# Two chained 3x3 convolutions on TensorE: float32 products on sixteen 32x32 parts of the array in place of split float16 operands on four 64x64 parts

## The edit

- The products take the float32 operands as they are. A job has four turns, of 4, 2, 2 and 1 taps; a tap is four products on 32x32 parts, and four turns of different jobs can run side by side on the sixteen parts. The halves, the scaling of the weights and the powers of two that guarded their range go away.
- VectorE normalises: for the second convolution in place in the image, in one instruction for each piece; for the first into a buffer whose edges it clears. ScalarE keeps the evictions and small copies.
- All eight images have a buffer of their own in SBUF (five before), and so have the small tiles, so that waits for a buffer go away.
- For image 0 the deviation is worked out on VectorE, with only the power on GpSimd.
- The planner has new durations and derives priorities from latest start times.

The core of the diff:

```diff
-TAPS = (4, 2)
+SETS = 4
+TAPS = (4, 2, 2, 1)
...
-COLUMN, ROUND, REST, DRAIN, HOP = 5 / 12, 5.7, 400.0, 300.0, 100.0
+COLUMN, ROUND, REST, DRAIN, HOP = 20 / 12, 5.0, 400.0, 300.0, 100.0
...
-def steps_of(delta):
-    return [(hl, tap) for hl in PRODUCTS for tap in range(TAPS[delta])]
...
+def tap_time(job):
+    return columns(job) * COLUMN + ROUND
...
-        xs = [sb(f"x_{p}", [P, SIDE, SIDE]) for p in range(XB)]
-        hi1, lo1 = two("hi1", [P, SIDE, SIDE], F16), two("lo1", [P, SIDE, SIDE], F16)
-        hl0 = two("hl0", [P, 2, REG + 1, REG + 1], F16)
-        d0 = sb("d0", [P, REG, REG])
+        xs = [sb(f"x_{n}", [P, SIDE, SIDE]) for n in range(images)]
+        op0 = [sb(f"op0_{p}", [P, REG + 1, REG + 1]) for p in range(2)]
...
+            def normalise0(n, p):
...
+                done(nc.vector.tensor_scalar(to[:, r0:r0 + rows, 0:REG], xs[n][:, SRC + r0:SRC + r0 + rows, SRC:SIDE],
+                                             neg_mean[0][n][:, 0:1], rstd[0][n][:, 0:1], ALU.add, ALU.mult))
...
+            def normalise1(n, p):
                 r0, rows = pieces_of(n)[p]
...
+                area = xs[n][:, r0:r0 + rows, :]
+                dve.wait_ge(centred[1], n + 1)
+                dve.wait_ge(rstd_ready[1], n + 1)
+                nc.vector.tensor_scalar(area, area, neg_mean[1][n][:, 0:1], rstd[1][n][:, 0:1], ALU.add,
+                                        ALU.mult).then_inc(op1_ready, 1)
...
             def group_sums(kind, n):
                 pe.wait_ge(moments[kind], n + 1)
                 pe.wait_ge(group_in, 16)
-                sums_free()
-                sums_written.append(("sums", kind, n))
-                ins = nc.tensor.matmul(psg[:, 2 * kind:2 * kind + 2], group[:], mvs[kind][n % 2][:], start=True, stop=True)
-                if kind:
-                    ins = nc.tensor.matmul(psg[:, 4:5], ones[:], mvs[kind][n % 2][:, 1:2], start=True, stop=True)
-                ins.then_inc(sums[kind], 1)
...
+                nc.tensor.matmul(psg[:, 2 * kind:2 * kind + 2], group[:], mvs[kind][n][:], start=True,
+                                 stop=True).then_inc(sums[kind], 1)
...
             def product(turn, k):
...
-                for j in range(2):
+                for j in range(4):
                     c = j ^ job.shift
                     a = c ^ delta
-                    lanes = slice(H * a, H * a + H)
-                    dy, dx = (c if delta else tap // 2), tap % 2
-                    col = (2 * dy + dx) * P + H * c
+                    lanes = slice(Q * a, Q * a + Q)
+                    dy = c // 2 if across_y else (k // (1 if across_x else 2))
+                    dx = c % 2 if across_x else k % 2
+                    col = (2 * dy + dx) * P + Q * c
...
-                    mm = nc.tensor.matmul(acc[H * j:H * j + H, turn.bank, 0:rows * cols].rearrange("p (y x) -> p y x", x=cols),
-                                          w[lanes, col:col + H], rhs[lanes, y:y + rows, dx:dx + cols],
-                                          start=turn.nth == 0 and k == 0, stop=turn.nth == 1 and k + 1 == len(turn_steps))
-                    if k + 1 == len(turn_steps):
+                    mm = nc.tensor.matmul(acc[Q * j:Q * j + Q, turn.bank, 0:rows * cols].rearrange("p (y x) -> p y x", x=cols),
+                                          weights, rhs[lanes, y:y + rows, dx:dx + cols],
+                                          start=turn.nth == 0 and k == 0, stop=turn.nth == SETS - 1 and k + 1 == TAPS[delta])
+                    if k + 1 == TAPS[delta]:
                         mm.then_inc(turned[turn.bank], 1)
```

More of the change, by code:

```diff
@@ L39 @@
 CH1 = OUT // L1_ROWS
-FINE = [(0, 9)] + [(9 + 8 * k, 8) for k in range(7)]
+FINE = [(0, 9), (9, 8), (17, 8), (25, 8), (33, 16), (49, 16)]
 COARSE = [(0, 17)] + [(17 + 16 * k, 16) for k in range(3)]
@@ new lines, in tap_time, with latest_starts @@
+def tap_time(job):
+    return columns(job) * COLUMN + ROUND
+def latest_starts(items, operands, due, end):
+    users = {}
+    for name, sources in [*[(name, item[3]) for name, item in items.items()], *operands.items()]:
+        for source in set(sources):
+            users.setdefault(source, []).append(name)
+    missing = {name: len(users.get(name, [])) for name in [*items, *operands]}
+    bound = {name: end for name in missing}
+    bound.update(due)
+    ranked = sorted(due, key=due.get)
+    for (_, n, conv, part), later in zip(ranked, ranked[BANKS - 2:]):
+        bound["evict" if conv else "add", n, part] = due[later]
+    front = {}
+    ready = [name for name in missing if not missing[name]]
+    while ready:
+        name = ready.pop()
+        if name in items:
+            on, time, image, sources = items[name]
+            front[name] = bound[name] - time * STRETCH[min(image, 2)] - 2000.0 * (on == "dma")
+        else:
+            sources = operands[name]
+            front[name] = min(bound[name] - 2000.0, due.get(name, end))
+        for source in set(sources):
+            bound[source] = min(bound[source], front[name] - MARGIN)
+            missing[source] -= 1
+            if not missing[source]:
+                ready.append(source)
+    for name, (_, _, image, _) in items.items():
+        if name[0] == "load":
+            front[name] = min(front["load", name[1], q] for q in range(len(PIECES)) if q >= name[2])
+    return {name: front[name] - 1000.0 * ((0.0, *SOONER)[image] if image < 3 else 0.0)
+            for name, (_, _, image, _) in items.items()}
@@ L137, in work_order, with item, after @@
+def work_order(images):
+    items = {}
+    def item(image, name, on, time, *sources):
+        items[name] = (on, time, image, sources)
+    def after(name, n):
+        return [(*name, n - 1)] if n else []
+    fixed, per = TIME["op"]
+    for c in range(2):
+        item(0, ("w", c), "dma", 700)
+    item(0, ("group",), "dma", 200)
+    item(0, ("small",), "dma", 1500)
+    item(0, ("constants",), "pool", TIME["constants"], ("small",))
     for n in range(images):
-        late, early = due0(n), due1(n)
+        on = "dve" if n < EARLY else "pool"
@@ L139, in work_order @@
         last = len(pieces_of(n)) - 1
         for q, (r0, r1) in enumerate(PIECES):
-            before = [("lo1", n - XB, len(pieces_of(n - XB)) - 1)] if n >= XB else []
-            item(("load", n, q), "dma", 78 * (r1 - r0), n + 0.1 * q, *before)
+            item(n, ("load", n, q), "dma", (95 if n == 0 else 80) * (r1 - r0))
         for k, (r0, rows, c0, cols, q) in enumerate(STATS):
-            item(("stat", n, k), "dve", 150 + 1.04 * rows * cols, late - 7 + 0.1 * q, ("load", n, q))
-        item(("src", n), "dve", TIME["src"], late - 5.5, *[("stat", n, k) for k in range(len(STATS))])
@@ L146, in work_order @@
-        on = "dve" if n == 0 else "pool"
+            item(n, ("stat", n, k), "dve", 150 + 1.04 * rows * cols, ("load", n, q))
+        item(n, ("src", n), "dve", TIME["src"], *[("stat", n, k) for k in range(len(STATS))], *after(("src",), n))
         for p, (_, rows) in enumerate(parts_of(n)):
[L148 to L152, removed]
@@ L169, in work_order @@
-        for k in range(N0):
-            item(("add", n, k), "dve", TIME["add2" if n == 0 and SHIFTS_FIRST[k] else "add"], -100, ("job", n, 0, k))
+            item(n, ("op0", n, p), "dve", fixed + per * rows * REG + TIME["edges"], ("means", 0, n), ("rstd", 0, n),
+                 *[("add", n - 2, k) for k in range(N0) if n >= 2])
+        for k in range(N0):
+            item(n, ("add", n, k), "dve", TIME["add"], ("job", n, 0, k))
+            item(n, ("rstat", n, k), "dve", TIME["rstat"][on], ("add", n, k) if n < EARLY else ("clear", n))
@@ new lines, in work_order @@
+        if n >= EARLY:
+            item(n, ("clear", n), "pool", TIME["clear"], *[("add", n, k) for k in range(N0)], *([("clear", n - 1)] if n > EARLY else []))
+        item(n, ("region", n), "dve", TIME["region"], *[("rstat", n, k) for k in range(N0)], *after(("region",), n))
+        item(n, ("pad1", n), "dve", TIME["pad1"], ("means", 1, n), *after(("pad1",), n))
+        item(n, ("fold", n), on, TIME["fold"][on], ("rstd", 1, n), *after(("fold",), n))
+        for p, (r0, rows) in enumerate(pieces_of(n)):
+            item(n, ("op1", n, p), "dve", fixed + per * rows * SIDE, ("pad1", n), ("rstd", 1, n))
@@ L171, in work_order @@
         for k in range(CH1):
-            item(("evict", n, k), "act", TIME["evict"], -100, ("job", n, 1, k))
+            item(n, ("evict", n, k), "act", TIME["evict"], ("job", n, 1, k))
             if k % 2:
[L174 to L177, removed]
+                item(n, ("store", n, k // 2), "dma", 1300, ("evict", n, k - 1), ("evict", n, k))
@@ L185, in work_order @@
[L185 to L189, removed]
+            item(n, ("mom", kind, n), on, TIME["mom"][on][kind], (("src", "region")[kind], n), *([("constants",)] if kind else []),
+                 *after(("mom", kind), n))
+            item(n, ("sums", kind, n), "pe", TIME["sums"], ("mom", kind, n), ("group",))
```

(164 more changed lines are left out.)

467 lines of the change are left out of this document (136 added, 331 removed).

## The program it belongs to

```python
def gn(v, G=16, eps=1e-5):          # per image and group of 2 channels
    g = v.reshape(8, G, 2, 128, 128)
    m, s = mean(g, (2, 3, 4)), var(g, (2, 3, 4))
    return ((g - m) / sqrt(s + eps)).reshape(v.shape)

x = x + L0_conv(gn(x), w0, b0)      # by FFT of size 256, cropped so that only a part of
                                    # the output plane is not the bias alone
x = x + L1_conv(gn(x), w1, b1)      # plain 3x3, padding 1
```

## Baseline

| | |
|---|---|
| median of 3 runs | 214.97 us (214.26 to 217.55) |
| the profiled execution | 214.85 us, its span 213.1 us |
| granted TensorE clock, mean | 0.997 of full speed |
| TensorE products | 204.3 us busy, 96% of the span, 3322 records |
| TensorE weight loads | 122.7 us, 58%, 3325 records |
| VectorE, ScalarE, GpSimd | 143.9 us (68%), 143.8 us (67%), 110.1 us (52%) |
| share of the chain that ended last | TensorE 87%, SyncE's queue 4%, DMA 3%, VectorE 2% |

### One profiled run, no edit

The page is one execution under the profiler, slowest core; times in us unless marked ns, Lnnn a source line. Parts: engine busy times, 40 slices in busy tenths (PEclk is TensorE's granted clock), DMA queues, the critical chain, the costliest instruction groups (busy, mean ns, idle before and its releaser), DMA issues.

```text
span 213.1 us, 7992 instructions
## 1 busy us (share of the span) xinstructions
PE 204.3 (96%) x3322; PEld 122.7 (58%) x3325; DVE 143.9 (68%) x292; ACT 143.8 (67%) x182; POOL 110.1 (52%) x348
## 2 busy tenths in 40 slices
PE   7999898999999999999999999999999999999990
PEld 2344546556567557755675576556765777555550
DVE  3668789899579967995799669965673476242200
ACT  2106330697499879874888889598958896699522
POOL 5513470405677767666768673878646803630000
PEclk9999999999999999999999999999999999999998
DMA  6899991000995079528940625052605172336336
GB/s 232 287 329 416 408 411 74 0 3 3 256 383 168 3 197 353 159 98 251 349 113 3 200 84 118 5 179 80 146 0 166 37 195 104 102 103 195 107 105 192
DMA packets 12373, 35.23 MB, mean 165 GB/s; under 512 B 2288, under 2 KB 2544, under 8 KB 12336
## 3 DMA queue, kind: packets, MB, share of 16 engines
q1 hardware_dynamic: 12336, 34.71, 49.5%
HBM read 17.93 MB, written 16.78 MB: 163 GB/s over the span
## 4 chain that ended last, share of the span: by engine, by line
PE 87%; SPq 4%; DMA 3%; DVE 2%; issue 2%; ACTq 0%; DVEq 0%; ACT 0%
PE acc L871 79%; PE acc L815 4%; DMA x<-x 3%; PE psg L802 2%; DVE bn L553 2%; SPq L496 1%; SPq L479 1%; PE psg L804 1%; SPq L505 1%; ACTq L312 0%; SPq L506 0%; DVE hl L609 0%; SPq L497 0%; SPq L504 0%; SPq L508 0%
## 5 line engine op out<-in xcount | busy, mean ns | idle before, releaser
L871 PE MATMUL acc<-lo,w_hi 64*64 64x512 f16 x768 | 84.3, 380 | 0.0
L871 PE MATMUL acc<-hi,w_hi 64*64 64x512 f16 x768 | 83.9, 380 | 0.0
L871 PE MATMUL acc<-hi,w_lo 64*64 64x512 f16 x768 | 83.8, 380 | 0.0
L710 ACT ACTIVATE stage<-acc,out_bias,unscale 128x512 f32<-128x512 f32 x64 | 47.9, 773 | 19.0 <-PE acc L871 18.6
L626 DVE SCALAR_TENSOR_TENSOR lo<-x,rstd,hi 128x1040 f16<-128x1040 f32 (+3 forms) x36 | 41.9, 1177 | 14.7 <-ACT hi L701 14.6
L871 PE MATMUL acc<-hl,w_hi 64*64 64x374 f16 (+1 forms) x576 | 44.9, 328 | 1.9 <-DVE hl L609 1.0
L553 DVE BATCH_NORM_STATS2 bn<-x 128x6 f32<-128x374 f32 (+6 forms) x88 | 43.9, 547 | 3.7 <-DMA x<-x 3.6
L871 PEld LDWEIGHTS acc<-lo,w_hi 64*64 64x64 f16 x768 | 35.6, 107 | 17.2
L871 PEld LDWEIGHTS acc<-hi,w_lo 64*64 64x64 f16 x768 | 35.7, 107 | 16.5
L871 PEld LDWEIGHTS acc<-hi,w_hi 64*64 64x64 f16 x768 | 35.6, 107 | 16.6 <-issue 0.4
L701 ACT ACTIVATE hi<-x,rstd 128x1040 f16<-128x1040 f32 (+3 forms) x36 | 38.5, 1078 | 2.7 <-POOL rstd L427 1.3
(11 more groups left out here) (108 smaller groups left out, 171.4 us busy)
## 6 DMA issues: line engine op xcount, KB each, us to landing
out<-stage SPq DMA_DIRECT2D x39, 256.0 KB, 3.4
x<-x SPq DMA_DIRECT2D x8, 715.0 KB, 6.6
x<-x SPq DMA_DIRECT2D x8, 552.5 KB, 8.4
x<-x SPq DMA_DIRECT2D x8, 455.0 KB, 7.5
out<-stage SPq DMA_DIRECT2D x7, 512.0 KB, 2.7
x<-x SPq DMA_DIRECT2D x8, 390.0 KB, 4.0
out<-stage SPq DMA_DIRECT2D x22, 128.0 KB, 2.6
w_base<-w SPq DMA_DIRECT2D x1, 256.0 KB, 2.7
```

The lines of the kernel that those rows point to most:

```text
L710: nc.scalar.activation(stage[:, k // 2, 512 * (k % 2):512 * (k % 2) + 512], acc[:, bank, :], ACT.Identity, bias=out_bias[n % 2][:, 0:1], s ...
L871: mm = nc.tensor.matmul(acc[H * j:H * j + H, turn.bank, 0:rows * cols].rearrange("p (y x) -> p y x", x=cols), w[lanes, col:col + H], rhs[l ...
```

## On the chip

The edit cost 18.4% of the run time.

The changed kernel takes 255.48 us (median) where the kernel before took 216.18 us beside it: a ratio of 1.184, 95% interval 1.168 to 1.199. The profiled execution took 254.36 us, its span 252.4 us, with the granted clock at 0.997 as before. The ratio leaves out the executions in the slower state, one of the changed kernel at 301.4 us with the clock at 0.757 among them.

What follows compares the result with a forecast made beforehand. TensorE was taken to bound the kernel from about 45 us on, its 162.9 us stretch unchanged (perhaps 7 us saved, given back by small sums); 4 and 2 us gained at the start left about 6 of 215: 208 us, range 199 to 224.

Steps and rivals of the forecast that it cites:

- the long stretch of TensorE keeps its length: TensorE from 44.98 to 207.86 us: stays 162.9 us long, as array work hardly changes and sixteen parts replace four.
- 7 us saved by fewer products: TensorE's long stretch: fewer, longer products lose less time between them, perhaps 7 us.
- half a microsecond more for each of 14 small sums: TensorE's long stretch: each sum must wait for longer products to drain, giving back the perhaps 7 us gained.
- The strongest way to slower: Sixteen float32 streams with twice the weight loads don't run fully at once: 10% on 163 us, 225 us; slower 0.25.
- The gain at the start: Before the first block at 44.98 us: one in-place pass 4 us, shorter chain 2 us; about 6 us left.

## Afterwards

### Why the prediction was wrong

It said 208 us and gave slower a chance of 0.25; the kernel went from 216.2 to 255.5 us.

**The step that failed: "the long stretch of TensorE keeps its length".** The prediction counted the array's work, found it the same (157.6 us in both kernels, worked out from columns and parts at 2.4 GHz), and let sixteen 32x32 parts do it in the 162.9 us that four 64x64 parts had needed. The stretch took 199.5 us. The main cause is that sixteen parts side by side do not take float32 products at the rate of their columns. In a stream of TensorE alone, with no waits and no hand-over of banks, such a product of 512 columns took 63.1 ns, where its columns ask for 53.3 (four times 512 at 2.4 GHz, over sixteen parts) and where a float16 one on four 64x64 parts, as the kernel before has them, took 54.6. On eight of the sixteen parts the same float32 product ran at its columns' rate (106.6 ns for 106.7), on four 64x64 parts as well (213.2 for 213.3), and float16 products on sixteen parts ran at theirs while they ran (13 ns). So neither float32 nor the sixteen parts lose the time by themselves: both together do.

**The sum by this rate.** The gapless stretch went from 162.9 to 199.5 us. It holds 2,896 products of the convolutions (5,792 records), before 2,948. At 63.1 ns each they take 183 us; 13 small sums over the groups, at about 1.3 us each by estimate (the changed kernel's 10 us windows hold 293 records with a sum and 333 without, next to each other: 40 records at half of 63.1 ns), bring it to 199. The sum takes products of 374 and 408 columns, a fifth of them, at the same 63.1 ns: in the kernel, where they run beside long ones, they come hardly faster. The last line is a window with 512 columns alone.

```profile
140.00:150.00 10.00, 10.00 (x293) 7.00 (x280) 2.02 (x3) 1.55 (x3) 2.87 (x9) 1.00 0.08 17
150.00:160.00 10.00, 10.00 (x333) 8.65 (x326) 3.68 (x9) 2.75 (x4) 1.89 (x8) 1.00 0.52 129
...
220.00:230.00 10.00, 10.00 (x326) 9.45 (x308) 0.00 (x0) 2.64 (x4) 0.00 (x0) 1.00 0.43 110
```

These are windows of the changed kernel: TensorE products, weight loads, VectorE, ScalarE, GpSimd, clock, DMA.

The prediction set 7 us saved by fewer products against half a microsecond more for each of 14 small sums. Fewer products there were not: a block needs 36 before and after, as it says itself, and each of them now stands as two records. The stretch holds 13 sums; what one costs more than before was not measured by itself. And 6 us off 215 are 209, not 208.

**Whether the count or the columns set the lower rate is not settled.** With half of the rows in eight ninths of the taps the array's work fell from 157.6 to 87 us and the time only from 255.5 to 241.3 us. That looks like the count, but this run met another limit: TensorE stood still 33 times in it, 26.8 us in all, nearly always some 127 records or a multiple of that apart, while the changed kernel has no pause in its long stretch. In streams of TensorE alone the same pauses come after every 128 pairs of weight load and product, about as often as a block of instructions arrives. They are why float32 products of 256 columns took 55.1 ns on average, though they came 37 ns apart between the pauses. Leaving out four ninths of the taps instead, with whole products and all waits and hand-overs in place, brought the time to 180.5 us: 53 ns for each product left out, which count and columns would both give. What this run does show is that waits, hand-overs and the other engines don't hold the kernel at 255 us.

**The strongest way to slower was the right mechanism, at half its size.** It said that sixteen float32 streams with twice the weight loads might not run fully at once, and put 10% on the stretch, 225 us. The stretch grew by 22%. The rows that it quoted, 55 ns per float16 product on four parts where the columns ask for 53.3, showed that four parts keep up; no row held sixteen parts or a wide float32 product, so that those would keep up too was assumed.

The Trainium skill, "TensorE: Matmul & The Clock Gate", section "Wait — 56ns, not 53.3ns?", says that the start-to-start distance of products never drops below about 25 ns however small they are. The runs do not bear this out for products on different parts: between the pauses float16 products of 512 columns started 13 ns apart on sixteen parts, and the records of float32 ones of 256 columns 19 ns apart. So this floor does not explain why 512 float32 columns on sixteen parts, which ask for a pair every 26.7 ns, got one every 31.6.

**The gain at the start came, and was lost.** The prediction gave 4 us to one pass in place of centring and halves and 2 us to the shorter chain ahead of the first convolution. The first convolution's first product moved from 22.1 to 15.3 us, the second's from 44.9 to 35.9. But TensorE then ran short of work between 38 and 47 us (two pauses of 0.6 and 0.8 us in the chain, and few records around them), and the gapless stretch began at 47.05 us, 2 us later than before. By 60 us the array had done 20.4 us of work, before 21.6 (worked out from the products started by then).

```profile
L728 PE MATMUL acc<-x,folded x512: 584/587/612, 35.9 to 245.9; 32*32 32x512 f32 x171
```

**Two rivals fell.** That jobs hand over banks and parts by a plan with too short a product: planning each with 45 ns more left the time at 256.4 us, and the stream without any hand-over is nearly as slow as the kernel. That the waits at the opening of a job hold up the queue: without the repeated ones it took 253.2 us, about 2 us of 39.

**What stays open** is why sixteen float32 parts do not reach the rate of their columns. It is not the clock, which was full, and not the arrival of instructions, for the stream of 512 columns has no pauses and still takes 63.1 instead of 53.3 ns. A limit on reading the operands, by which the time would go with the columns, is not excluded. The Trainium skill gives TensorE a queue of 64 entries that can pull weight loads forward ("TensorE: Matmul & The Clock Gate", table at the head); sixteen float32 products are 64 such entries, and eight parts with float32 or sixteen with float16, which leave half of them free, ran at full rate. That would fit, but no run here shows the queue itself.

### What to carry to other kernels

Before cutting TensorE's work into smaller parts, time the very product that the design needs, alone and on all parts at once: the count of columns was right on eight parts and short by 18% on sixteen. Count instructions as well, with two pairs of weight load and product for each float32 product: where TensorE waited for its instructions here, 128 pairs took 3.45 us or more, 27 ns a pair on average, with 256 float32 columns and with 512 float16 ones alike. "97% busy" says that some part is at work; records per microsecond, beside what the columns ask for, say how many. To tell count from length, halve each of them by itself, and look for new pauses in the trace before reading the time: a change that takes one limit away can meet the next at once.

### What the runs showed of the hardware that was not expected

- Float32 products run at four column times where the parts are few: 106.6 ns per product of 512 columns on eight 32x32 parts, 213.2 on four 64x64 parts, with all weight loads hidden. The Trainium skill, "FP8 and Floating Point Precision", section "TensorE Precision Notes", gives four passes for a float32 product; these two streams agree.
- With sixteen parts the same product takes 63.1 ns, 18% more than its columns.
- Where pairs of weight load and product come fast enough, TensorE pauses after every 128 of them: 16 times for 0.7 to 1.3 us in the stream of 256 float32 columns, while the instruction queue moved 17 blocks.
- Waits that have long been met are not free in TensorE's queue: four of them before every 36 products made the stream 3.6 us longer, 112 ns for each opening (66.2 against 63.1 ns per product).
